# Rotary steps from one projection with exchanged rows, and wider value products, in an attention kernel

## The edit

A rotary step of the loop makes one projection. The rows of the weights are put in another order, in which the two halves of a head alternate row by row. VectorE multiplies the projection by the sines into `RA` and by the cosines in place; two transfers write the odd rows of `RA` to the even rows of `RSW` and the even to the odd; three slots after the projection VectorE subtracts `RSW`. The projection has bank 0 for itself, and all else that used the ring has the other three. For three of four query tiles the high probabilities meet all 130 columns of the values in one product instead of 65 and then 64; ScalarE copies the low columns out at the end of a chunk, and VectorE adds them before the division. The first pair keeps both projections.

```diff
-WORK_BANKS, FIRST_WORK_BANKS = 4, 3
-HIGH_LAG = 2
-WB = P + HD
-WCOLS = PAIRS * WB
+WORK_BANKS, RING_BANKS = 4, 3
+SWAP_LAG = 3
+HIGH_LAG = SWAP_LAG + 1
+FIRST_COLS = 2 * P
+WCOLS = (PAIRS + 1) * P
+WIDE = 3
-ROPE_SLOTS = (0, 3, 9, 13, 15, 19, 21, 23)
+FIRST_ROPE_SLOTS = (0, 4, 8, 11, 14, 17, 21, 24)
+ROPE_SLOTS = (-3, 1, 5, 10, 14, 17, 21, 24)
+STACK_SLOTS = (17, 29, 37, 39)
...
-BANKS = [1 + n % FIRST_WORK_BANKS if n < len(PROLOGUE) else RING[(n - len(PROLOGUE)) % WORK_BANKS]
-         for *_, n in ALL_WORKS]
+BANKS, _ring = [], 0
+for _kind, _a, _e, _ in ALL_WORKS:
+    if _kind == "rope" and _e:
+        BANKS.append(0)
+    else:
+        BANKS.append(1 + _ring % RING_BANKS)
+        _ring += 1
...
+        def sums(c, at, tiles, n):
+            return bass.AP(OO, c % 2 * CH + at, [[2 * CH, P], [LCOLS, tiles], [1, n]])
...
+            def exchange(k, pair_):
+                m = (pair_ - 1) * ROPES + k
+                sp.wait_ge(rope_halves, m + 1)
+                for row in range(2):
+                    sp.dma_start(RSW[row:P:2, :], RA[1 - row:P:2, :]).then_inc(halves_exchanged, 16)
...
                     for t in range(max(0, k0 + j - 4 * c), 4):
-                        o = OO[:, c % 2, t * P:t * P + L + 1]
+                        o = OO[:, c % 2, t * LCOLS:t * LCOLS + L + 1]
                         ts = slice(t * P, (t + 1) * P)
-                        pe.matmul(o, PH[:, b, j, ts], LS[:, k0 + j, 0:L + 1],
-                                  start=(k0 + j + t == 0), stop=False, skip_group_check=True)
-                        pe.matmul(o[:, 0:L], PH[:, b, j, ts], LS[:, k0 + j, LOW:LOW + L],
-                                  start=False, stop=False, skip_group_check=True)
+                        if t < WIDE:
+                            pe.matmul(OO[:, c % 2, t * LCOLS:(t + 1) * LCOLS], PH[:, b, j, ts], LS[:, k0 + j, 0:LCOLS],
+                                      start=(k0 + j + t == 0), stop=(k0 + j == 4 * c + t), skip_group_check=True)
+                        else:
+                            ...
                         mm = pe.matmul(o, PL[:, b, j, ts], LS[:, k0 + j, 0:L + 1],
                                        start=False, stop=(k0 + j == 4 * c + t), skip_group_check=True)
...
             def norm(c, e, chunks, units):
                 v.wait_ge(unit_summed, units + PBUF)
-                o = OO[:, c % 2, :].rearrange("p (t n) -> p t n", n=P)
-                v.reciprocal(RL[:, c % 2, :], o[:, :, L]).then_inc(rl_ready, 1)
+                v.wait_ge(parts_copied, chunks + 1)
+                v.tensor_tensor(sums(c, 0, WIDE, L), sums(c, 0, WIDE, L), OLOW[:, :, :], ALU.add).then_inc(parts_added, 1)
+                v.reciprocal(RL[:, c % 2, :].unsqueeze(2), sums(c, L, 4, 1)).then_inc(rl_ready, 1)
...
+            def rotate(k, pair_, bank):
...
+                v.wait_ge(rope_ready, 2 * ROPES + m + 1)
+                v.tensor_tensor(RA[:, :], WK[:, bank, :], SIN[:, cs], ALU.mult).then_inc(rope_halves, 1)
+                v.wait_ge(rope_halves, m + 1)
+                v.tensor_tensor(WK[:, bank, :], WK[:, bank, :], COS[:, cs], ALU.mult).then_inc(rope_scaled, 1)
+
+            def add_halves(k, pair_, bank):
...
+                v.wait_ge(rope_scaled, m + 1)
+                v.wait_ge(low_ready, m + ROPES - (RB_BUFS - 1))
+                v.wait_ge(halves_exchanged, 32 * (m + 1))
+                v.tensor_tensor(rb[:, k % RB_BUFS, :], WK[:, bank, :], RSW[:, :], ALU.subtract).then_inc(rope_summed, 1)
...
                 works(first)
+                if rope_of_slot(w, SWAP_LAG):
+                    add_halves(*rope_of_slot(w, SWAP_LAG), 0)
                 works(second)
...
+            def low_sums(c, chunks, units):
+                act.wait_ge(unit_summed, units + PBUF)
+                act.wait_ge(parts_added, chunks)
+                act.activation(OLOW[:, :, :], sums(c, LOW, WIDE, L), ACT.Copy).then_inc(parts_copied, 1)
...
+                    low_sums(CHUNK_END[u], chunk(e, CHUNK_END[u]), w)
```

More of the change, by code:

```diff
@@ L66 @@
 FIRST_TRANSPOSES = TOTAL - 1 + TURN_LAG
-ROPE_SLOTS = (0, 3, 9, 13, 15, 19, 21, 23)
+FIRST_ROPE_SLOTS = (0, 4, 8, 11, 14, 17, 21, 24)
+ROPE_SLOTS = (-3, 1, 5, 10, 14, 17, 21, 24)
+ROPE_AT = {pair * SLOTS + at: (k, pair + 1) for pair in range(PAIRS - 1)
+           for k, at in enumerate(ROPE_SLOTS if pair else FIRST_ROPE_SLOTS)}
+STACK_SLOTS = (17, 29, 37, 39)
 ROPE_PARTS = ((0, 0), (0, 1), (1, 0), (1, 1), (0, 2), (0, 3), (1, 2), (1, 3))
@@ L86, in rope_of_slot @@
 def rope_of_slot(w, lag):
[L88 to L91, removed]
+    return ROPE_AT.get(w - lag)
 def pieces_of_slot(w):
@@ L106, in works_of_slot @@
         place.append(("max", p, e))
[L107 to L110, removed]
+    if rope_of_slot(w, 0):
+        k, pair = rope_of_slot(w, 0)
+        second.append(("rope", k, 2 * pair))
     for n, (lag, kind) in enumerate(((TURN_LAG, "turn"), (OUT_LAG, "out"))):
@@ L134 @@
 ALL_WORKS += [use for places in WORKS for place in places for use in place]
-RING = [0] + [1 + (len(PROLOGUE) + j) % FIRST_WORK_BANKS for j in range(FIRST_WORK_BANKS)]
 FFN_ADDED, _seen = {}, 0
@@ L177, in build @@
         WQ = sb("WQ", [P, WCOLS])
[L178 to L181, removed]
+        RA = sb("RA", [P, CH])
+        RSW = sb("RSW", [P, CH])
+        WQH = sb("WQH", [P, WCOLS], F16)
+        WQL = sb("WQL", [P, WCOLS], F16)
+        WKH = sb("WKH", [P, WCOLS], F16)
+        WKL = sb("WKL", [P, WCOLS], F16)
         GGH = sb("GGH", [P, PAIRS * D], F16)
@@ L198, in build @@
         OTL = sb("OTL", [P, 2, CH], F16)
+        OLOW = sb("OLOW", [P, WIDE, L])
         RL = sb("RL", [P, 2, 4])
@@ L252, in build @@
         G32 = XN[:, 0:PAIRS, :].rearrange("p t d -> p (t d)")
-        LAST_BANKS = [WK[:, bank, :] for bank in BANKS[-4:]]
+        LAST_BANKS = [WK[:, bank, :] for bank in [0] + BANKS[-3:]]
         E4 = (ST[:, 0, :], ST[:, 1, :], LAST_BANKS[0], LAST_BANKS[2])
@@ L291, in build @@
         rope_product, rope_swapped = sem("rope_product"), sem("rope_swapped")
+        rope_halves, rope_scaled, rope_summed = sem("rope_halves"), sem("rope_scaled"), sem("rope_summed")
+        halves_exchanged = sem("halves_exchanged")
         high_ready, low_ready = sem("high_ready"), sem("low_ready")
@@ L305, in build @@
         rl_ready, acc_ready = sem("rl_ready"), sem("acc_ready")
+        parts_copied, parts_added = sem("parts_copied"), sem("parts_added")
         x1_stats, x1_std, x1n, x1t, x1t_copied = (sem("x1_stats"), sem("x1_std"), sem("x1n"), sem("x1t"),
@@ L318, in build, with other_blocks @@
         block = ctx.enter_context(nc.Block())
[L320 to L327, removed]
         def first_block(w):
-            return w[:, 0:WB]
+            return w[:, 0:FIRST_COLS]
+        def other_blocks(w):
+            return w[:, FIRST_COLS:]
         def bank_of(n):
@@ L355, in bank_read @@
             if kind == "rope":
-                return rope_product, e // 2 * (2 * ROPES) + a + 1
+                return (rope_summed, (e // 2 - 1) * ROPES + a + 1) if e else (rope_product, a + 1)
             if kind == "max":
@@ L384, in _ @@
                 sp.dma_start(SIN[:, cs], sinT[:, cs]).then_inc(t_in[half], 16)
-            sp.dma_start(WQ[:, WB:], wqT[:, WB:]).then_inc(w_in[1], 16)
+            sp.dma_start(other_blocks(WQ), other_blocks(wqT)).then_inc(w_in[1], 16)
             for half in range(2):
-                sp.dma_start(WKU[half * L:half * L + L, WB:], wkT[:, WB:]).then_inc(w_in[2], 16)
+                sp.dma_start(other_blocks(WKU)[half * L:half * L + L, :], other_blocks(wkT)).then_inc(w_in[2], 16)
             sp.dma_start(CO[:, :], cols).then_inc(rest_in, 16)
@@ L436, in _, with slot @@
             mrow(0, 2)
[L438 to L453, removed]
+            def exchange(k, pair_):
[3 more added lines that the diff above has]
+                    sp.dma_start(RSW[row:P:2, :], RA[1 - row:P:2, :]).then_inc(halves_exchanged, 16)
+            def slot(w):
+                first, second = WORKS[w]
+                for kind, a, e, _ in second:
+                    if kind == "mrow":
+                        mrow(e, a)
+                    elif kind == "rope":
+                        exchange(a, e // 2)
+                pair_, at = divmod(w, SLOTS)
+                if pair_ + 1 < PAIRS and at in STACK_SLOTS:
+                    stack(pair_ + 1, *divmod(STACK_SLOTS.index(at), 2))
+            for w in range(TOTAL):
+                slot(w)
             for n in range(CYCLES * NCH):
@@ L576, in w @@
                 def w(t):
-                    at = (2 * block_ + swapped) * P
+                    at = (block_ + 1 if block_ else swapped) * P
                     return t[:, at:at + P]
@@ L629, in values @@
                     for t in range(max(0, k0 + j - 4 * c), 4):
-                        o = OO[:, c % 2, t * P:t * P + L + 1]
+                        o = OO[:, c % 2, t * LCOLS:t * LCOLS + L + 1]
                         ts = slice(t * P, (t + 1) * P)
```

(89 more changed lines are left out.)

## The computation

```python
xn = layernorm(x)                                    # x: 2048 x 128
q  = (xn @ wq.T)                                     # 16 heads of 64
kv = xn @ w_kv_down.T                                # 2048 x 64
k, v = kv @ w_k_up.T, kv @ w_v_up.T                  # 16 heads of 64
def rotate_half(x): return concat([-x[..., 32:], x[..., :32]])
q = q * cos + rotate_half(q) * sin
k = k * cos + rotate_half(k) * sin
scores = q @ k.T / sqrt(64) + causal
out = softmax(scores) @ v
x = x + out @ wo.T + ffn(xn)
...                                                  # second layer
```

## Baseline

| | before |
|---|---|
| time, median of three runs | 804.17 us (803.83 to 806.47) |
| the profiled execution: its time, its span | 804.16 us, 802.4 us |
| TensorE matmul, busy | 760.3 us (95%) |
| VectorE, busy | 663.1 us (83%) |
| GpSimd, busy | 618.6 us (77%) |
| ScalarE, busy | 493.7 us (62%) |
| chain that ended last: TensorE, VectorE | 70%, 20% |

### One profiled run, no edit

One profiled execution on the slowest core, in us unless ns is written; L12 is line 12 of the kernel. 1 busy time (PEld: TensorE's weight loads), 2 busy tenths in 40 slices (PEclk: granted clock), 3 DMA queues, 4 the chain that ended last, 5 costly groups with the idle time before them and its releaser, 6 DMA issues.

```text
span 802.4 us, 24533 instructions
## 1 busy us (share of the span) xinstructions
PE 760.3 (95%) x9962; PEld 503.7 (63%) x9962; DVE 663.1 (83%) x1620; ACT 493.7 (62%) x857; POOL 618.6 (77%) x521
## 2 busy tenths in 40 slices
PE   4678999999999999999999999999999999999877
PEld 2334666766676667666776667666766667676534
DVE  7959898888988899888878897989888987774684
ACT  6755666566666667566656665666656566666654
POOL 1176989789987989798878988798979988988200
PEclk9959999999999999999999999999999999999999
DMA  8351011301031011301120102201130113000224
GB/s 247 88 123 36 2 41 42 81 2 42 9 72 44 6 37 42 80 2 42 42 63 19 41 2 57 66 3 41 42 81 3 41 41 81 2 3 2 55 52 105
DMA packets 25808, 37.70 MB, mean 47 GB/s; under 512 B 5472, under 2 KB 11232, under 8 KB 25696
## 3 DMA queue, kind: packets, MB, share of 16 engines
q1 hardware_dynamic: 25696, 36.13, 18.8%
HBM read 6.69 MB, written 1.05 MB: 10 GB/s over the span
## 4 chain that ended last, share of the span: by engine, by line
PE 70%; DVE 20%; issue 5%; ACT 4%; POOL 1%; DMA 0%; ACTq 0%; DVEq 0%; POOLq 0%
PE ST L614 12%; PE ST L615 12%; PE WK L592 11%; PE OO L634 7%; PE OO L636 7%; PE OO L632 7%; DVE MP L1102 5%; DVE WK L1098 2%; DVE WK L1151 2%; DVE XN L1154 2%; DVE XN L1159 1%; PE ST L618 1%; PE WK L644 1%; PE WK L580 1%; PE WK L582 1%
## 5 line engine op out<-in xcount | busy, mean ns | idle before, releaser
L1404 ACT ACTIVATE PR<-ST,SX 128x512 f32<-128x512 f32 (+3 forms) x640 | 378.3, 620 | 207.3 <-PE ST L615 129.2
L1593 POOL TENSOR_TENSOR PL<-PR 128x1024 f16<-128x1024 f32 x192 | 362.4, 1896 | 66.7 <-ACT PR L1404 66.0
L1102 DVE TENSOR_REDUCE MP<-WK 128x1 f32<-128x512 f32 x384 | 259.9, 685 | 63.1 <-PE WK L592 61.4
L632 PE MATMUL OO<-LS,PR 128*128 128x65 f16 x2176 | 230.6, 192 | 0.4 <-POOL PL L1598 0.2
L634 PE MATMUL OO<-LS,PR 128*128 128x64 f16 x2176 | 230.2, 193 | 0.0
L636 PE MATMUL OO<-LS,PL 128*128 128x65 f16 x2176 | 229.7, 192 | 0.0
L614 PE MATMUL ST<-QS,KK 128*128 128x512 f16 (+3 forms) x640 | 222.4, 348 | 2.2 <-ACT PR L1404 0.3
L592 PE MATMUL WK<-KK,QS 128*128 128x512 f16 (+3 forms) x640 | 222.6, 351 | 1.8 <-DVE MP L1102 1.1
L615 PE MATMUL ST<-QM,KL 65*128 65x512 f16 (+3 forms) x640 | 223.5, 349 | 0.0
L632 PEld LDWEIGHTS OO<-LS,PR 128*128 128x128 bf16 x2176 | 201.7, 97 | 27.7 <-POOL PL L1598 0.6
L634 PEld LDWEIGHTS OO<-LS,PR 128*128 128x128 bf16 x2176 | 200.1, 97 | 23.1
(11 more groups left out here) (257 smaller groups left out, 886.8 us busy)
## 6 DMA issues: line engine op xcount, KB each, us to landing
KK<-SG SPq DMA_DIRECT2D x62, 128.0 KB, 2.4
QS<-SG SPq DMA_DIRECT2D x60, 128.0 KB, 2.3
QM<-SG SPq DMA_DIRECT2D x30, 128.0 KB, 2.4
KL<-SG SPq DMA_DIRECT2D x30, 128.0 KB, 2.3
SG<-COS SPq DMA_DIRECT2D x16, 128.0 KB, 2.3
X<-x SPq DMA_DIRECT2D x4, 256.0 KB, 4.2
COS<-cosT SPq DMA_DIRECT2D x2, 512.0 KB, 7.0
SIN<-sinT SPq DMA_DIRECT2D x2, 512.0 KB, 10.7
```

The source lines that it names most:

```text
L632: pe.matmul(o, PH[:, b, j, ts], LS[:, k0 + j, 0:L + 1], start=(k0 + j + t == 0), stop=False, skip_group_check=True)
L1102: v.tensor_reduce(best, WK[:, bank_of(n), 0:w], AX.X, ALU.max).then_inc(piece_done, 1)
L1404: act.activation(PR[:, g % PBUF, j, n0:CH], ST[:, scores_bank(g, j), n0:CH], ACT.Exp, scale=SX[:, min(g // (2 * UNITS), 1):min(g // (2 * U ...
L1593: pool.tensor_tensor(PL[:, b, :, :], PR[:, b, :, :], PH[:, b, :, :], ALU.subtract).then_inc(low_probs, 2)
```

## Forecast, written ahead of the run

The prediction took TensorE to bound the loop until VectorE or GpSimd becomes the limit: 804.2 us less 34.5 on TensorE and 1 for preparing the weights, plus 10 of lost gain, about 779 us, between 766 and 797.

## Timing with the edit

Run time went up by 3.1%.

The changed kernel took 830.2 us (827.09 to 832.04) against 805.1 us for the kernel before on the same chip: a ratio of 1.0307, 95% interval 1.0275 to 1.0339. It is 25 us slower. The profiled execution spans 825.3 us against 802.4 us. From the first value product to the last the loop lasts 706.5 us (63.1 to 769.6 us) instead of 678.9 us (68.1 to 747.0 us), so all of the loss lies in the loop, though the loop begins 5.0 us earlier.

A forecast was written before the change was run, and what follows sets the result against it.

The forecast's parts named there:

- What TensorE saves: In the loop, 140 projection matmuls fewer, about 30 us, and 1,536 products fused, 4 to 5 us: about 34 us.
- the shorter preparation: Preparation of the weights: becomes shorter and may add 1 us to the gain.
- What VectorE pays: At ends of chunks, 64 additions of 0.35 us, 22 us, and waits of 0.4 us for ScalarE's copy, 26 us.
- The step that failed: Over the loop, VectorE's slack of about 95 us absorbs about 82 us, so only 10 us of gain are lost.
- The prediction's rival: In each of 320 slots VectorE releases three banks too late, 0.15 us more, 48 us, near 817 us; chance 0.08.

## Afterwards

### Why the prediction was wrong

The forecast was 779 us, faster; measured were 830 us, slower by 25.

**The main cause** of the loss is the end of a chunk. At each of 64 such ends VectorE needs the low columns that ScalarE copies, and the copy stands in ScalarE's queue among exponentials; at 38 of them VectorE stood idle for it, 29.0 us in all, and then added. What stands behind this in VectorE's queue comes late: row maxima that TensorE needs for its next transpose, and passes that free accumulator banks. The wide value products alone, put into the kernel before, took 833.9 us, 28 us more than before; without copy and addition they took 802.4 us, so copy and addition cost 31 us. With both kept, and wait, addition and division moved behind the first maxima of the slot, it was 816.9 us: 17 of the 31 us came from their place in VectorE's queue. How the other 14 divide between copy and addition wasn't separated.

**What TensorE saves** was right as far as the spacing shows. 140 matmuls of 512 columns at 0.215 us make 30 us; the wide products gained 3.5 us where 4 to 5 were forecast. The matmuls kept their spacing: three narrow products took 0.09 us, a wide and a narrow one too. For the shorter preparation 1 us was forecast; the loop begins 5.0 us earlier (63.1 against 68.1 us), and what of it the weights gave wasn't separated.

**What VectorE pays** was right in its terms, 0.36 us for an addition where 0.35 was forecast, and 0.45 us on average for the wait (29.0 us over 64) where 0.4 was.

**The step that failed** is the sum drawn from them: "VectorE's slack is 13 us in 90, ... about 95 us over the loop", of which the 34 us taken from TensorE and the 22 and 26 us added "use up about 82", so that 10 us of the gain were counted as lost. Some 60 were: 35.5 us of gain were forecast, and the kernel came out 25 us slower. Slack was treated as an account for the whole loop. In the changed kernel VectorE was still idle 14 us of 90 (busy 75.92 us, against 76.69 before), and yet TensorE, idle 0.3 us of 90 before, now idled 6.7 us. VectorE's idle time came as waits for TensorE and ScalarE, between its own delays; with maxima that TensorE transposes one slot after their last piece, and few banks between the engines, a delay reached TensorE before slack could absorb it: at one end of a chunk VectorE had waited 0.81 us for the copy until 454.80 us, and TensorE then stood idle for 0.67 us, until 457.30, for the maxima behind it. What had to be asked was how far VectorE may fall behind within a slot or two. That the slack was "nearly all" waiting for TensorE was also more than the rows gave: 25.4 us of waits for TensorE in 270 us, where 13 in 90 make 39.

**The rotary part** lost its gain the same way, by waits. Alone, with the value products and the division of before, it took 813.1 us, 7 us more than before, where 30 fewer were forecast; measured against the forecast it missed by more than the wide products alone did (37 us against 32). The projection holds accumulator bank 0 until VectorE subtracts the exchanged rows three slots later. With projections at least four slots apart, so that TensorE doesn't ask for the held bank in the very slot in which VectorE is to read it, and with one set of transfers of the next pair's keys and queries issued ahead of an exchange instead of behind it, it took 798.7 us: 14 us went with these two waits together. TensorE then still idled 17 of 540 us (150 to 690 us), nearly all of it waiting for the other three banks and for late maxima; what three banks instead of four cost wasn't isolated, as three attempts to free bank 0 early brought in slower passes of VectorE.

The prediction's rival was a delay of 0.15 us in each of 320 slots, 817 us, as VectorE, held in order by the exchange and the copy, releases the three banks too late. It had the queue right, with a chance of 0.08, and was still too small. And the banks alone aren't it: the wide products alone lost 28 us with all four banks in the ring, and 12.4 of the 21 us that TensorE waited there between 150 and 690 us were for late maxima at the transposes.

The parts don't add up: 28 and 7 us alone, 25 together. With all three named waits attacked at once (VectorE's order, the spacing of the projections, the earlier transfers) and no work less, the whole change took 808.1 us, a ratio of 1.0034 instead of 1.0307, so about 22 of the 25 us are explained. Why it didn't fall below the kernel before isn't shown piece by piece: TensorE still idled 28 of 540 us, 12.7 of them ahead of transposes that now wait for the later division and 10.0 for late maxima.

### What to carry to other kernels

Idle time of an engine that isn't the limit is no reserve for work that another engine waits for: count how late it may be within the lead that buffers give, not its slack over the loop. Where an engine works in order, put a result that comes from another engine's queue behind work that is ready; here that order was worth 17 us with the wide products alone. A buffer that is held across a transfer should be asked for again only later than it is released, not in the same slot: TensorE's waits for the held bank, 8.0 us of 540, were gone where projections stood at least four slots apart instead of three.

### What the hardware showed unexpectedly

A pass of VectorE with both operands in SBUF waited for GpSimd. With one operand in an accumulator bank the subtraction over 512 columns took 680 to 690 ns each time; with both in SBUF its median was 1,477 ns, up to 1,929 (duration min/median/max; the rotary part alone, first with spaced projections, then with the cosine product in SBUF):

```profile
L1189 DVE TENSOR_TENSOR XN<-WK,RSW x48: 680/681/690, 155.0 to 645.3; 128x512 f32<-128x512 f32 x48
L1188 DVE TENSOR_TENSOR XN<-XN,RSW x48: 681/1477/1929, 155.0 to 656.9; 128x512 f32<-128x512 f32 x48
```

In the run that subtracted a single column such a pass took up to 1.78 us. One of them in that run, with the GpSimd pass beside it:

```profile
453.94 1.78 DVE L1191 TENSOR_TENSOR XN<-XN,RSW 128x1 f32<-128x1 f32 x1
453.80 1.89 POOL L1618 TENSOR_TENSOR PL<-PR 128x1024 f16<-128x1024 f32 x1
```

VectorE's single column starts just behind the start of a GpSimd pass and ends with it, at 455.72 us beside 455.69. Another, begun at 164.84 us, later in a GpSimd pass from 163.88 to 165.77, was shorter and ended at 165.79, after 0.95 us. The wait is shown as the instruction's own duration, not as idle time. The Trainium skill, SBUF — State Buffer, "Who interferes with whom", says that a VectorE instruction with two SBUF inputs contends with a GpSimd instruction that reads SBUF, and that the ports they share are an exclusive lock. This trace agrees: 151 ns at the least and 1,780 at the most for one column.
